# A two-batch attention and expert kernel: an early, split product for batch 0's keys and values, and ScalarE weighing expert products

## The edit

Four things change together. The keys and values of batch 0 are multiplied as two pieces of 256 columns, `keys` between the first attention's steps and `last_values` after the layer norm's transposes; batch 0 now uses bank sc1 and batch 1 bank sc0. For the halves (batch 0, first four), (batch 0, last four) and (batch 1, last four) ScalarE copies the third product to SBUF scaled by the squared score, one expert at a time (`weigh`), and VectorE forms h with a single multiplication over the four experts; the half (batch 1, first four) stays as it was. The DMAs are issued in another order: w3 after more of GpSimd's early steps, then w2, then w1; the query weights alone and kvw when w3 has landed. Many steps of all engines' lists stand in another order. In the diff below "..." stands for lines left out.

```diff
         th = each("th", [128, E, HID])
+        up3_scaled = each("up3_scaled", [128, E, HID])
         silu2 = each("silu2", [128, E, HID])
...
         first_banks, third_banks = (up[0], sc[2]), (up[1], sc[3])
-        kv_banks = (sc[0], sc[1])
+        kv_banks = (sc[1], sc[0])
         value_banks = ((gen[0], gen[0]), (gen[1], sc[2]))
...
         stored_last = sem("stored_last")
+        q_in = sem("q_in")
+        ln_eps_dve = {s: sem(f"ln_eps_dve{s}") for s in "PMF"}
+        weighed = {(b, k): sem(f"weighed_{b}_{k}") for b in range(B) for k in range(2)}
         bias_out, bias_kept = sem("bias_out"), sem("bias_kept")
...
             sp.dma_start(ebias[:, :], io["e_b"].to_broadcast([128, E])).then_inc(small_in, 16)
-            sp.wait_ge(w1_cast, 16)
-            sp.dma_start(qof[:, :, :, :], io["qof"]).then_inc(qof_in, 16)
+            sp.wait_ge(w3_cast, 16)
+            sp.dma_start(qof[:, 0, :, :], io["qof"][:, 0, :, :]).then_inc(q_in, 16)
+            sp.dma_start(kvw[:, :, :], io["kvw"]).then_inc(kv_in, 16)
             sp.wait_ge(pv0, nth(pv0, 0))
-            sp.dma_start(kvw[:, :, :], io["kvw"]).then_inc(kv_in, 16)
+            sp.dma_start(qof[:, 1:3, :, :], io["qof"][:, 1:3, :, :]).then_inc(qof_in, 16)
             sp.dma_start(sw2[:, :], io["sw2"]).then_inc(sw2_in, 16)
...
                                 ALU.add, ALU.mult).then_inc(ln_eps[s], 1)
-                pool.wait_ge(ln_eps[s], nth(ln_eps[s], b, 1))
+                pool.wait_ge(ln_eps[s], 1 if s in "PM" else nth(ln_eps[s], b, 1))
                 pool.wait_ge(halves, 1)
...
             def root(s, b):
-                pool.wait_ge(ln_eps[s], nth(ln_eps[s], b, 1))
+                pool.wait_ge(ln_eps_dve[s], 1)
                 pool.wait_ge(halves, 1)
...
             def sum_query_weights():
-                pool.wait_ge(qof_in, 16)
-                pool.wait_ge(nm0, nth(nm0, 1))
+                pool.wait_ge(q_in, 16)
+                pool.wait_ge(nm0, nth(nm0, 1, 2))
                 P.tensor_tensor(q_sum[:, :], qof[:, 0, 0, :], qof[:, 0, 1, :], ALU.add).then_inc(q_summed, 1)
...
             exponent()
+            zeros()
             shares()
-            zeros()
             identity()
+            key_weights()
             root('P', 0)
-            key_weights()
+            values(0)
+            split_bias()
+            rsqrt('P', 1)
             load_cast(w3, 'w3', w3_cast)
-            rsqrt('P', 1)
-            values(0)
+            values(1)
+            load_cast(w2, 'w2', w2_cast)
             load_cast(w1, 'w1', w1_cast)
-            values(1)
-            split_bias()
             sum_query_weights()
-            load_cast(w2, 'w2', w2_cast)
             root('M', 0)
...
                 act.wait_ge(bias_out, 1)
-                copy(kv_bias[:, :], sc[1][:, :]).then_inc(bias_kept, 1)
+                copy(kv_bias[:, :], sc[0][:, :]).then_inc(bias_kept, 1)
+
+            def weigh(b, k):
+                act.wait_ge(ups, nth(ups, b, k + 1))
+                act.wait_ge(squares_done, nth(squares_done, b, 1))
+                for e in range(4 * k, 4 * k + 4):
+                    nc.scalar.activation(up3_scaled[b][:, e, :], third_banks[k][:, e % 4 * HID:(e % 4 + 1) * HID],
+                                         ACT.Identity, scale=squared[b][:, e:e + 1]).then_inc(weighed[b, k], 1)
 
...
             pair_queries(0, 1)
+            turned(ctxT, ctxT_out, ctxT_kept, 1)
+            max0_rows(0, 0)
             pair_keys(1, 0)
-            turned(ctxT, ctxT_out, ctxT_kept, 1)
             pair_keys(1, 1)
-            max0_rows(0, 0)
             exp_first(0, 0, 0)
             exp_first(0, 0, 1)
+            exp_first(0, 0, 2)
             pair_queries(1, 0)
-            exp_first(0, 0, 2)
             exp_first(0, 0, 3)
...
             exp_first(0, 1, 1)
+            raw_first(0, 0)
             exp_first(0, 1, 2)
-            raw_first(0, 0)
             max0_rows(1, 0)
...
             exp_first(1, 0, 2)
+            keep_bias()
             exp_first(1, 0, 3)
...
             exp_first(1, 1, 1)
+            turned(x2nT, x2nT_out, x2nT_kept, 0)
             exp_first(1, 1, 0)
-            turned(x2nT, x2nT_out, x2nT_kept, 0)
             raw_first(1, 0)
...
             exp_gate(0)
-            keep_bias()
+            squares_keys(0)
+            keep_values(0)
             raw_first(1, 1)
+            scale_keys(0)
             tanh_experts(0, 0)
-            squares_keys(0)
+            weigh(0, 0)
             tanh_experts(0, 1)
-            keep_values(0)
-            scale_keys(0)
+            weigh(0, 1)
             squares_keys(1)
+            tanh_shared(0)
             turned(x2nT, x2nT_out, x2nT_kept, 1)
             keep_hidden(0, 0)
-            tanh_shared(0)
             keep_norm(1)
+            keep_values(1)
             exp_gate(1)
-            keep_values(1)
             pair_second_keys(0, 0, 0)
+            pair_second_keys(0, 0, 1)
             keep_hidden(0, 1)
-            pair_second_keys(0, 0, 1)
+            pair_second_keys(0, 1, 0)
             scale_keys(1)
-            pair_second_keys(0, 1, 0)
+            pair_second_keys(0, 1, 1)
             tanh_experts(1, 0)
-            pair_second_keys(0, 1, 1)
+            tanh_experts(1, 1)
             turned(x2T, x2T_out, x2T_kept, 0)
-            tanh_experts(1, 1)
             pair_second_keys(1, 0, 0)
+            weigh(1, 1)
+            tanh_shared(1)
             pair_second_keys(1, 0, 1)
...
             squares(q_tok, square_q, ssq_q, q_taken, q_ssq, 0)
-            tanh_shared(1)
             keep_hidden(1, 0)
...
                 V.tensor_scalar(ve[s][b][:, :], mv[s][b][:, 1:2], EPS_LN, float(HD) if s == "P" else 1.0,
-                                ALU.add, ALU.mult).then_inc(ln_eps[s], 1)
+                                ALU.add, ALU.mult).then_inc(ln_eps_dve[s], 1)
 
...
             def center_queries():
-                dve.wait_ge(qof_in, 16)
+                dve.wait_ge(q_in, 16)
                 dve.wait_ge(qw_mean, 1)
...
 
+            def hidden_weighed(b, k):
+                dve.wait_ge(silu_done, nth(silu_done, b, k + 1))
+                dve.wait_ge(weighed[b, k], 4)
+                V.tensor_tensor(h_tok[b][:, 4 * k:4 * k + 4, :].rearrange("t e h -> t (e h)"),
+                                silu2[b][:, 4 * k:4 * k + 4, :].rearrange("t e h -> t (e h)"),
+                                up3_scaled[b][:, 4 * k:4 * k + 4, :].rearrange("t e h -> t (e h)"), ALU.mult)\
+                    .then_inc(hid_done, 4)
+
             def add_experts(b):
...
             add_eps('P', 0)
-            constants()
             ln_apply_halves()
             ln_moments('P', loaded[1], 16, 1)
+            constants()
             max_first(0, 0, 0)
...
             max0_split(0, 0)
+            max_first(0, 1, 0)
             ln_apply('P', 1)
-            max_first(0, 1, 0)
             max_first(0, 1, 1)
...
             ln_apply('M', 0)
-            center_queries()
             gate(0)
             divide_first(1)
-            silu(0, 0)
+            center_queries()
             add_first(1)
             ln_moments('M', x1_done, nth(x1_done, 1), 1)
-            hidden(0, 0)
+            silu(0, 0)
+            hidden_weighed(0, 0)
             ln_apply('M', 1)
             silu(0, 1)
-            hidden(0, 1)
+            hidden_weighed(0, 1)
             shared_hidden(0)
...
             q_bias(0)
-            hidden(1, 1)
+            hidden_weighed(1, 1)
             shared_hidden(1)
...
             add_last(0)
+            add_both_last(0)
             add_second_last(0)
+            add_second_last(1)
             moments_last(0)
-            add_second_last(1)
             moments_last(1)
...
             add_eps('F', 1)
-            add_both_last(0)
             add_both_last(1)
...
                 pe.wait_ge(consts_made, 2)
-                pe.wait_ge(exp0, nth_exp(1, 0, 1))
+                pe.wait_ge(exp0, nth_exp(1, 0, 0))
                 for f in range(4):
-                    last = mm(sc[1][:, f * 128:(f + 1) * 128], kv_parts[:, f, :], ident_b[:, :], start=True, stop=True)
+                    last = mm(sc[0][:, f * 128:(f + 1) * 128], kv_parts[:, f, :], ident_b[:, :], start=True, stop=True)
                 last.then_inc(bias_out, 1)
 
-            def keys_values(b):
+            def project(b, first, last):
+                for c in range(C):
+                    mm(kv_banks[b][:, first:last], ctxT[b][:, c, :], kvw[:, c, first:last], start=c == 0, stop=False)
+                pe.wait_ge(bias_kept, 1)
+                pe.wait_ge(share_set, 1)
+                return mm(kv_banks[b][:, first:last], share[:, :], kv_bias[:, first:last], start=False, stop=True)
+
+            def keys(b):
                 pe.wait_ge(ctxT_kept, nth(ctxT_kept, b, 1))
...
 
-                pe.wait_ge(*(summed(1, 0, 1) if b else summed(1, 1, 0)))
-                if b == 0:
```

(57 more changed lines are left out.)

## The computation

```python
x = x + heads8(layernorm(x), ctx, ctx)         # softmax attention, channels as rows, 16 a head
x = x + moe(layernorm(x))                      # 8 experts, top 2 by gate, one shared expert
x = x + xattn(layernorm(x), ctx)               # 16 heads, keys and values from ctx (image rows)
x = x + layernorm(x) @ (w * scale_weight).T + bias

def moe(x):                                    # per token and expert
    xb = x * score                             # 0 for all but the two chosen experts
    h = silu(xb @ w1.T) * (xb @ w3.T)
    out = sum_over_experts(h @ w2.T) + shared(x)
def xattn(x, ctx):
    k = rms_norm(ctx @ k_w.T + k_b); v = ctx @ v_w.T + v_b
    q = rms_norm(x @ q_w.T + q_b)
    return softmax(q k / 4) v @ o_w.T + o_b
```

## Where the time went without the edit

| what | value |
|---|---|
| median of 3 runs | 72.62 us (72.29 to 72.63) |
| profiled execution, its own time | 72.72 us |
| span of its slowest core (core 4) | 71.0 us; the others 69.6 to 70.3 us |
| PE, DVE, ACT, POOL busy over the span | 90%, 71%, 55%, 28% |
| from 20 to 24 us: PE, DVE, ACT busy | 4.00, 2.33, 2.44 us |
| from 24 to 28 us: PE, DVE, ACT busy | 2.16, 1.41, 2.41 us |
| from 28 to 34 us: PE, DVE, ACT busy | 5.97, 4.23, 3.38 us |
| from 34 to 46 us: PE, DVE, ACT busy | 11.36, 11.05, 10.85 us |
| from 46 to 60 us: PE, DVE, ACT busy | 13.66, 10.65, 6.35 us |
| granted TensorE clock, core 4 | 1.000 |
| casting DMAs (w1, w3, w2), median from issue to landing | 8.3 us |
| DMA of kvw, from issue to landing | 6.3 us |

### Its profile

How to read it: one execution, slowest core, us unless ns; L and a number is a source line. 1 busy time by engine, 2 the same in 40 slices (tenths; PEclk the granted TensorE clock), 3 DMA queues, 4 the chain that set the end, 5 groups by cost and what they waited for, 6 DMA issues and landing times. The chain is left out here.

```text
span 71.0 us, 1903 instructions; the slowest of 8 cores (69.6 to 71.0 us)
## 1 busy us (share of the span) xinstructions
PE 63.8 (90%) x700; PEld 42.8 (60%) x700; DVE 50.6 (71%) x151; ACT 39.0 (55%) x106; POOL 19.5 (28%) x52
## 2 busy tenths in 40 slices
PE   4999999999999945999999979899989999899840
PEld 1343569666748523754577838575769778577630
DVE  4763998957549512785998799959971899488860
ACT  3567415939239293744699989843287406701200
POOL 6453970000000091000821079607440000080030
PEclk9999999999999999999999999999999999999999
DMA  0741508995059934927100000000000000000202
GB/s 0 221 36 61 153 4 155 180 159 102 2 62 321 326 113 37 215 49 259 51 0 0 0 0 0 0 5 0 0 9 0 0 0 9 0 0 0 74 0 74
DMA packets 2456, 4.75 MB, mean 67 GB/s; under 512 B 528, under 2 KB 1552, under 8 KB 2448
## 3 DMA queue, kind: packets, MB, share of 16 engines
q1 hardware_dynamic: 1728, 2.96, 14.5%
q0 software_dynamic: 432, 1.57, 13.4%
q10 hardware_dynamic: 288, 0.11, 0.5%
HBM read 5.95 MB, written 0.26 MB: 88 GB/s over the span
## 5 line engine op out<-in xcount | busy, mean ns | idle before, releaser
L732 DVE TENSOR_REDUCE nmax<-sc 128x2 f32<-128x512 f32 x8 | 5.2, 686 | 1.6 <-PE sc L1076 1.6
L998 PE MATMUL up<-idle 128*128 128x512 bf16 (+1 forms) x13 | 5.3, 556 | 1.0 <-DVE idle L697 1.0
L540 ACT ACTIVATE probs<-sc 128x512 f32<-128x512 f32 x9 | 4.9, 602 | 1.6 <-PE sc L1101 1.6
L1092 PE MATMUL sc<-q_pair,xc 32*128 32x256 f32 x36 | 5.4, 389 | 0.0
L824 DVE TENSOR_REDUCE nmax<-sc 128x4 f32<-128x512 f32 x6 | 3.8, 686 | 1.9 <-PE sc L1233 1.9
L432 POOL TENSOR_TENSOR q_sum<-qof 128x256 f32<-128x256 f32 x1 | 0.7, 725 | 14.5 <-DMA qof<-in_qof 14.5
L1076 PE MATMUL sc<-k_pair,xnP 32*128 32x512 f32 x16 | 4.6, 695 | 0.0
L1121 PE MATMUL gen<-probs,val 128*32 128x128 f32 x128 | 4.3, 276 | 0.0
L1092 PEld LDWEIGHTS sc<-q_pair,xc 32*128 32x128 f32 x36 | 3.5, 184 | 0.9 <-issue 0.2
L732 DVE TENSOR_REDUCE nmax<-up 128x2 f32<-128x512 f32 x5 | 3.2, 680 | 0.9 <-PE up L1076 0.9
L1121 PEld LDWEIGHTS gen<-probs,val 128*32 128x32 f32 x128 | 3.3, 109 | 1.0 <-issue 0.9
(11 more groups left out here) (224 smaller groups left out, 177.8 us busy)
## 6 DMA issues: line engine op xcount, KB each, us to landing
w<-in_w POOLq DMA_DIRECT2D x3, 512.0 KB, 8.3
qof<-in_qof SPq DMA_DIRECT2D x1, 768.0 KB, 6.2
xc<-in_xc SPq DMA_DIRECT2D x4, 128.0 KB, 3.4
kvw<-in_kvw SPq DMA_DIRECT2D x1, 512.0 KB, 6.3
rows<-in_rows SPq DMA_DIRECT2D x1, 512.0 KB, 3.7
small<-in_small SPq DMA_DIRECT2D x1, 264.0 KB, 2.9
sw<-in_sw SPq DMA_DIRECT2D x1, 128.0 KB, 6.3
out_y<-probs SPq DMA_DIRECT2D x1, 128.0 KB, 1.7
```

The lines of the kernel that those rows point to most:

```text
L540: nc.scalar.activation(probs0[b][:, PAIR * g:PAIR * g + PAIR, :, j * 128:(j + 1) * 128], again_banks[b][j][g][:, :].rearrange("n (p i m) - ...
L732: V.tensor_reduce(nmax0[b][:, j, PAIR * g:PAIR * g + PAIR], score_banks[b][j][g][:, :].rearrange("m (p n) -> m p n", p=PAIR), AX.X, ALU.ma ...
L998: mm(out[:, 0:columns], idle[:, :].to_broadcast([128, 128]), idle[:, :].to_broadcast([128, columns]), start=True, stop=True)
L1092: mm(again_banks[b][j][g][:, :].rearrange("n (p i m) -> n p i m", p=PAIR, i=C)[:, :, i, :], pair_rows(xc[b][:, 1, :], g)[:, i * 128:(i + 1 ...
```

## Expected

From 34 to 46 us TensorE, VectorE and ScalarE were taken as nearly full. Minus 0.6 us plus 0.3 us gave about minus 0.3 us: 72.3 us, 8 times in 10 between 71.2 and 73.7 us.

## Timing with the edit

Change in run time: +7.6%.

| | before | after |
|---|---|---|
| median | 72.53 us (72.29 to 72.63, 4 runs) | 77.89 us (77.70 to 78.58, 4 runs) |
| ratio after to before | | 1.0764, 95% interval 1.0722 to 1.0807 |
| span of the slowest core | 71.0 us | 76.0 us |
| spans of the other cores | 69.6 to 70.3 us | 70.5 to 75.4 us |

The kernel is slower by 7.6%. Some executions of a kernel come out more than 1.5% above its fastest, in a slower state, and ratios and intervals leave these out. The page of the kernel after, on its slowest core (core 5): the span, the granted clock in tenths over 40 slices, and the chain of waits by engine and by line.

What follows compares the result with a forecast made beforehand.

Steps and rivals of the forecast that it cites:

- w1 was to land at 29.2 us, before TensorE wants it: Load of w1 behind w2: an estimated 3.7 us more for it, landing at 29.2 us; TensorE wants it at 29.76 us.
- the strongest way to end slower: w1 now follows w2, and the rows' load shares the queues with it; slower by over 0.5% had chance 0.34.
- its likeliest case: The forecast of 72.3 us, with w1 landing at 29.2 us; faster by over 0.5% had chance 0.44.
- The prediction's slow case, 73.7 us: If queue sharing costs w1 1.5 us and ScalarE's added work is not hidden, the kernel takes about 73.7 us.
- ScalarE's added work costs 0.3 us: Weighing adds 3.4 us to ScalarE, 1.15 us free from 34 to 46 us; delayed copies in batch 1's half cost 0.3 us.
- The early product and the new order give 0.6 us: Batch 0's second expert product starts about 1 us sooner; added transposes and the other batch's keys leave about 0.6 us gain.
- The hole of 1.71 us before the layer norm's transposes: TensorE waits 1.71 us for batch 0's layer norm; about 1 us was to be filled by moved work.

## Looking back

### Why the prediction was wrong

**The main cause.** The load of w1 was moved behind that of w2, which is issued only at about 20.5 us, when batch 0's weighted sums of the first attention are done. It landed at 32.8 us on the slowest core, 3.7 us after TensorE had come to its first expert product, and TensorE, idle meanwhile, fell to a granted clock of 0.50 for the 5.7 us after the wait. Putting that one load back early, with all else of the change kept, gave 71.41 us instead of 77.89 us. Giving the kernel before the new order of loads, w1 late and behind w2, and nothing else of the change, gave 78.34 us instead of 72.27 us.

**The step that failed: w1 was to land at 29.2 us, before TensorE wants it.** The prediction named the late w1 as the strongest way to end slower, but its likeliest case had no wait at all. It took 5.64 us for the load of w2 and an estimated 3.7 us more for w1, for which it names no row. The second term held: on the slowest core w2 landed at 29.52 us and w1 about 3.3 us later. The first was too small: w2 took 9.0 us, and 6.4 to 10.3 us over the cores. The 5.64 us were those of core 4, the shortest of all in the kernel before, where the other seven cores took 5.7 to 7.6 us. Nor is it the second load that stretched the first: with w1 issued early and w2 alone at the same moment, w2 took 8.8 us on the slowest core and 7.5 to 11.4 us over the cores. What the longer time goes with is the moment of issue: about 20 us, together with 640 KB of other weights, instead of 24 to 26 us. With those other loads held back the two still took 8.7 to 11.6 us, so the rest of the cause stays open.

In hindsight the kernel before had a better measure, as it has such a pair of loads too. Two lines of its timeline, core 4; the second is a load that waits for w1:

```profile
6.51 0.77 POOL L418 DMA_DIRECT2D w<-in_w  x1 [1.51 <-DMA xc<-in_xc]
...
18.67 0.33 SPq L302 DMA_DIRECT2D qof<-in_qof  x1
```

From the first issue of that pair to the landing of its second load are 18.67 - 6.51 = 12.2 us, and 10.9 to 12.2 us over the cores. Added to 20.5 us this gives 31.4 to 32.7 us; measured were 32.8 us on the slowest core and 30.2 to 33.6 us over the cores. Against 29.8 us, when TensorE wanted w1, that is a wait of 1.6 us or more. That the two agree so well is in part luck: the first pair's loads were issued 2 us apart and had other traffic beside them.

The Trainium skill, page "DMA: Bandwidth & Descriptors", section "Anatomy of one DMA — SWDGE (gpsimd) path", fits one load from GpSimd as about 2.0 us plus its bytes at 436 GB/s. For the 2 MB that w1 and w2 hold in f32 that would be an estimated 6.8 us; here the pair took 12.3 us from its issue, with the DMA engines shown at a share of 1.02 and 134 GB/s moved between 24 and 28 us. The measurement decides.

**The second miss: no price for the clock.** The prediction's slow case, 73.7 us, counted 1.5 us of sharing and ScalarE's work. With TensorE fed with idle products during the wait, and w1 as late as ever on the slowest core, the mean granted clock stayed at 0.992 or more and the time was 75.42 us: of the 6.5 us lost to the late load, 2.5 us are the clock and about 4.0 us the wait. The trace of the changed kernel gives the same size: 5.66 us of busy TensorE at 0.50 would be 2.8 us at full clock, a loss of 2.8 us. The Trainium skill, page "TensorE: Matmul & The Clock Gate", section "HAM oscillation — how this bites in real kernels", tells of waits for DMA that throttle the engine and reckons the loss as half of the throttled time; this case's trace agrees, 2.8 us reckoned against 2.5 us measured.

**ScalarE's added work costs 0.3 us: wrong in sign.** It was expected to delay the copies behind it. With w1 early, the kernel took 71.41 us with the weighing and 72.39 us without it: the weighing gives 1.0 us. Its price was right: four activations took 1.16 us, and VectorE's single multiplication 0.69 us instead of 1.11 us. But by the traces VectorE's chain from tanh to the hidden values was what set the time. ScalarE's last copy of batch 1's hidden values started 1.15 us sooner although ScalarE was 1.95 us busier from 34 to 46 us; 0.3 us of that the two cores differed already before the experts.

**The early product and the new order give 0.6 us: not seen.** Two readings failed here. The hole of 1.71 us before the layer norm's transposes, which the early product was to fill, belongs to core 4 alone. There GpSimd, which also forms the layer norm's scale, had waited for the query weights (first line); on the other seven cores the hole is 0.65 us, as on core 0 (second line):

```profile
24.97 0.72 POOL L432 TENSOR_TENSOR q_sum<-qof 128x256 f32<-128x256 f32 x1 [14.49 <-DMA qof<-in_qof]
```

```profile
26.55 0.44 PE L986 MATMUL gen<-ident_f,xnM 128*128 128x128 f32 x2 [0.65 <-DVE xnM L682]
```

After the change the hole is gone, but the transposes run at 25.5 to 26.5 us, where those seven cores had them before (25.8 to 26.6 us). And TensorE's being ahead brings VectorE nothing. With w1 early and without the weighing, batch 0's second expert product starts at 31.35 us on the slowest core, where it was at 33.23 us; but VectorE forms the hidden values of that half at 36.42 us, and it did so at 36.58 us:

```profile
31.35 1.03 PE L1204 MATMUL sc<-w,x2nT_b 128*128 128x512 bf16 x4
...
36.42 1.12 DVE L819 SCALAR_TENSOR_TENSOR h_tok<-silu,squared,sc 128x128 bf16<-128x128 f32 x4
```

Over the cores that step starts at 35.4 to 36.4 us and started at 35.2 to 36.6 us. The ratio of that kernel to the kernel before was 1.0023 (0.9986 to 1.0059): moving products into the hole brought nothing that can be measured. The parts of the new order were not tried apart.

**The sum.** Without the late load the whole change gives 0.9 us (ratio 0.987, 0.981 to 0.994), about 0.6 us more than the 0.3 us that was forecast, and nearly all of it from the term that was taken for a cost.

### What to carry to other kernels

When a load is issued later, lay its landing beside the time of its first use. Take its duration from all cores and not from the best one, and from a moment with as much other traffic: the same load took 5.6 us at one moment on one core and 11.4 us at another. If a wait on TensorE comes out of it, ask what it does to the clock: here a wait of 1.5 us left it alone, and waits of 3.2 to 4.3 us cost about 2.5 us more on the slowest core. Look at a hole on more than one core before you count on filling it. When an engine looks full, ask which engine the result waits for; work moved to a busier engine may still be a gain.

### What was not expected of the hardware

- The length of the wait did not decide alone whether the clock fell. In one execution of the changed kernel core 4 waited 3.8 us and kept a mean clock of 0.990; core 1 waited 3.3 us and had 0.977, core 5 waited 3.7 us and had 0.955. Their spans were 73.4, 74.1 and 76.0 us.
- With TensorE kept from being idle by products of idle data, the clock did not fall, and 77.89 us became 75.42 us, though these products compute nothing that is used.
- The same two casting loads, issued from 19.7 to 20.7 us on all cores of one execution, had the first landed between 26.4 us (core 3) and 30.9 us (core 2). With nothing of the same core beside them they still differed by 3.5 us between two cores.
